# A decoder layer on one core: the context split into fp16 halves ahead of its turning, which a transposing DMA does in place of TensorE, and the fills at other steps

**Profile.** How to read it: one execution, slowest core, us unless ns; L and a number is a source line. 1 busy time by engine, 2 the same in 40 slices (tenths; PEclk the granted TensorE clock), 3 DMA queues, 4 the chain that set the end, 5 groups by cost and what they waited for, 6 DMA issues and landing times.

```text
span 915.0 us, 22741 instructions
## 1 busy us (share of the span) xinstructions
PE 715.5 (78%) x8175; PEld 407.3 (45%) x8175; DVE 647.2 (71%) x1426; ACT 539.0 (59%) x904; POOL 547.2 (60%) x708
## 2 busy tenths in 40 slices
PE   5674658789988888898888888888976885778740
PEld 3563323344434444444444444443433435778740
DVE  5659865787787787877877877878686514676674
ACT  3230302388787787787787877877863584566520
POOL 5777831264667767768676656457635373545665
PEclk9766765699999999999999999999996697999975
DMA  5000055416242453552655432533422013334442
GB/s 148 33 0 2 0 114 89 82 34 106 87 73 79 72 123 95 82 113 66 120 104 165 77 82 57 91 67 52 82 81 37 13 35 102 122 126 152 151 127 54
DMA packets 59809, 75.42 MB, mean 82 GB/s; under 512 B 7907, under 2 KB 44099, under 8 KB 59715
## 3 DMA queue, kind: packets, MB, share of 16 engines
q1 hardware_dynamic: 56642, 70.82, 34.0%
q0 software_dynamic: 3072, 3.30, 1.4%
HBM read 43.24 MB, written 20.35 MB: 69 GB/s over the span
## 4 chain that ended last, share of the span: by engine, by line
PE 50%; DVE 19%; issue 11%; POOL 10%; DVEq 3%; POOLq 2%; ACT 2%; DMA 1%; SPq 1%; ACTq 0%
PE PS L1718 14%; PE PS L1685 12%; DVE mxs L1387 11%; PE PS L1510 4%; PE PS L1701 4%; POOL G L808 4%; PE PS L1511 3%; PE PS L1512 3%; POOL rows_dram L802 2%; PE PS L1548 2%; PE PS L1590 1%; PE PS L1607 1%; PE PS L1593 1%; DVEq L1390 1%; PE PS L1678 1%
## 5 line engine op out<-in xcount | busy, mean ns | idle before, releaser
L1387 DVE TENSOR_REDUCE mxs<-PS 128x1 f32<-128x481 f32 (+1 forms) x624 | 382.6, 651 | 128.7 <-PE PS L1685 119.1
L997 ACT ACTIVATE pr<-PS 128x800 f32<-128x800 f32 (+1 forms) x384 | 310.3, 837 | 114.6 <-PE PS L1701 112.6
L1685 PE MATMUL PS<-khi,qbd 64*128 64x481 f16 (+1 forms) x576 | 194.1, 390 | 72.1 <-DVE mxs L1387 68.2
L1718 PE MATMUL PS<-pr,vs 128*18 128x200 f32 x3072 | 171.1, 341 | 0.3 <-ACT pr L997 0.3
L1701 PE MATMUL PS<-qs,ks 57*128 57x200 f16 x1536 | 165.0, 253 | 2.4 <-ACT pr L997 2.3
L1685 PEld LDWEIGHTS PS<-khi,qbd 64*128 64x128 f16 x576 | 52.1, 94 | 175.5 <-DVE mxs L1387 135.7
L727 POOL TENSOR_TENSOR klo<-exact,khi 128x361 f16<-128x361 f32 x64 | 55.9, 875 | 93.7 <-ACT exact L926 93.7
L718 POOL TENSOR_TENSOR xlo<-exact,xhi 128x512 f16<-128x512 f32 (+1 forms) x48 | 52.7, 1100 | 90.5 <-ACT exact L918 90.5
L1718 PEld LDWEIGHTS PS<-pr,vs 128*18 128x18 f32 x3072 | 71.8, 98 | 58.0 <-issue 27.0
L1701 PEld LDWEIGHTS PS<-qs,ks 57*128 57x128 f16 x1536 | 68.2, 95 | 51.9 <-issue 31.2
L1510 PE MATMUL PS<-xT,wcur 128*128 128x128 f16 x320 | 57.4, 223 | 11.1 <-issue 9.8
(11 more groups left out here) (238 smaller groups left out, 1470.6 us busy)
## 6 DMA issues: line engine op xcount, KB each, us to landing
ks<-k_dram SPq DMA_DIRECT2D x192, 90.2 KB
ct<-in_ctx SPq DMA_DIRECT2D x16, 704.0 KB
wcur<-W_all SPq DMA_DIRECT2D x40, 256.0 KB
k_dram<-khi SPq DMA_DIRECT2D x16, 361.0 KB, 3.1
k_dram<-klo SPq DMA_DIRECT2D x16, 361.0 KB, 4.2
xt<-rows_dram SPq DMA_DIRECT2D x40, 64.0 KB, 2.0
eo_dram<-eo SPq DMA_DIRECT2D x40, 64.0 KB
wst<-in_L_ffn_Wg SPq DMA_DIRECT2D x8, 256.0 KB, 2.7
```

The lines of the kernel that those rows point to most:

```text
L997: nc.scalar.activation(pr[u % 4][0:w, :, :, :].rearrange("p g h q -> p g (h q)"), score[h][0:w], ACT.Exp, scale=SCALE).then_inc(exp_done, 1)
L1387: nc.vector.reduce_max(mxs[s][:, tile, c:c + 1], mxp[unit_slot(s, unit)][:, 0:CHW[c]], AXL.X)\
L1685: nc.tensor.matmul(dst, rows, khi[s][half, keys], start=True, stop=True).then_inc(mx_filled, 1)
L1718: last = nc.tensor.matmul(pvp[32 * c:32 * c + 2 * VW, 2 * N * h:2 * N * (h + 1)], vs[s][:, place:place + 2, :].rearrange("p g i -> p (g i) ...
```

**Starting point.**

- time, median of 3 (lowest, highest): 916.27 us (916.19, 916.81)
- profiled execution: time, span: 916.97 us, 915.0 us
- busy PE / DVE / ACT / POOL: 715.5 / 647.2 / 539.0 / 547.2 us
- mean busy share of 16 DMA engines in a phase: 0.45
- granted TensorE clock, 180 to 660 us: 1.00

**Computes.**

```python
def _L0_xattn_ref(q, k, v, qln_g, qln_b, kvln_g, kvln_b, Wq, Wk, Wv, Wg, bg, Wo):
    qn = _layernorm(q, qln_g, qln_b)
    q_ = qn @ Wq.T
    kk = _layernorm(k, kvln_g, kvln_b) @ Wk.T
    vv = _layernorm(v, kvln_g, kvln_b) @ Wv.T
...
    scores = jnp.einsum('bqhd,bkhd->bhqk', qh, kh) / np.sqrt(DHEAD)
    attn = jax.nn.softmax(scores, axis=-1)
    y = jnp.einsum('bhqk,bkhd->bqhd', attn, vh).reshape(b, lq, d)
    g = jax.nn.sigmoid(qn @ Wg.T + bg)
    return y * g @ Wo.T
```

**Patch.**

- POOL scales the normalized context in place in `ct`, casts it to fp16 (`xr[:, 0]`), and subtracts to get the low half (`xr[:, 1]`), in the normalization itself.
- One `dma_start_transpose` per batch on the SP queue turns both halves (128 partitions x 3072 fp16) into `xh`. It waits for the normalization and for the last V fill that reads the buffer. It is issued at the start of a phase for the batch after next.
- The fills T0 to T2 (TensorE), their two copies each (ACT) and the low halves of the context (POOL) are gone.
- K, V, Y, G and O stand in odd steps only; the routing fills of the last-but-one phase move by up to one step.
- The SP program is written out for all phases in place of a loop.

```diff
-FILLS = {1: "T0", 3: "T1", 5: "T2", 6: "Y0", 7: "K0", 9: "K1", 11: "K2", 12: "K3",
-         15: "G0", 18: "O0", 19: "V0", 22: "V1", 23: "V2"}
+FILLS = {3: "Y0", 5: "K0", 7: "K1", 9: "K2", 11: "K3", 13: "G0", 15: "O0", 17: "V0", 19: "V1", 21: "V2"}
...
-ROUTING = {1: "X0", 3: "X1", 5: "X2", 8: "L0", 13: "P0"}
+ROUTING = {1: "X0", 2: "X1", 4: "X2", 7: "L0", 12: "P0"}
...
-        xn = sb("xn", [P, KT, P], stack=early)
+        xr = sb("xr", [P, 2, KT, P], F16, early)
...
+            def turn_context(batch):
+
+                n, s = num(batch), batch[1]
+                sp.wait_ge(ctx_normed, n + 1)
+                if not isinstance(n, int) or n > 1:
+                    sp.wait_ge(w_filled, w_at("V2", n - 2) + 1)
+                sp.dma_start_transpose(xh[s][:, :, :].rearrange("p a (t k) -> p (a t) k", k=P),
+                                       xr[:, :, :, :].rearrange("p a t c -> p (a t c)")).then_inc(turned[s], 16)
...
             load_context((0, 1))
+            turn_context((0, 0))
             load_context((1, 0))
+            turn_context((0, 1))
...
             def phase(batch, has):
+                if "A" in has and (not isinstance(batch[0], int) or num(batch) >= 0):
+                    turn_context(later(batch, 2))
                 if staged(batch) is not None:
                     load_expert(staged(batch))
...
-            phases(sp, phase, peeled=8)
+            phases(sp, phase, peeled=B)
...
                 if not isinstance(n, int) or n > 0:
-                    pool.wait_ge(w_filled, w_at("T2", n - 1) + 1)
-                nc.gpsimd.tensor_tensor(xn[:, :, :], ct[s][:, :, :], widen(csm[:, 1, :], P, P), ALU.mult)\
-                  .then_inc(ctx_normed, 1)
+                    pool.wait_ge(turned[1 - s], 16 * (batch[0] + s))
+                nc.gpsimd.tensor_tensor(ct[s][:, :, :], ct[s][:, :, :], widen(csm[:, 1, :], P, P), ALU.mult)
+                pool.drain()
+                nc.gpsimd.tensor_copy(xr[:, 0, :, :], ct[s][:, :, :])
+                pool.drain()
+                nc.gpsimd.tensor_tensor(xr[:, 1, :, :], ct[s][:, :, :], xr[:, 0, :, :], ALU.subtract).then_inc(ctx_normed, 1)
...
-            low_context((0, 0))
             norm_context((0, 1))
...
-            low_context((0, 1))
             norm_context((1, 0))
...
-                if kind == "T":
-                    w = min(4 * P, S - 4 * P * k)
-                    cols = slice(4 * P * k, 4 * P * k + w)
+                if kind == "K":
                     if k == 0:
                         wait_past(act, klo_done, KC * n)
-                    nc.scalar.activation(xhi[s][:, cols], wk[:, 0:w], ACT.Copy)
-                    nc.scalar.activation(exact[:, cols], wk[:, 0:w], ACT.Copy).then_inc(w_read, 1)
...
-                if kind == "T":
-                    if k == 0:
-                        pe.wait_ge(ctx_normed, n + 1)
-                    for i in range(4 * k, min(4 * k + 4, KT)):
-                        w = P if i < KT - 1 else LAST
-                        last = nc.tensor.transpose(wk[:, P * (i - 4 * k):P * (i - 4 * k) + w], xn[0:w, i, :], ident[0:w, 0:w])
                 if kind == "K":
                     if k == 0:
-                        pe.wait_ge(xlo_done, TF * (n + 1))
+                        pe.wait_ge(turned[s], 16 * (batch[0] + 1))
                     cols = slice(KCW * k, KCW * k + KCW)
-                    last = split_product(wk[:, 0:KCW], WkTg[0][:, :], WkTg[1][:, :], xhi[s][:, cols], xlo[s][:, cols], True)
+                    last = split_product(wk[:, 0:KCW], WkTg[0][:, :], WkTg[1][:, :], xh[s][:, 0, cols], xh[s][:, 1, cols], True)
```

More of the change, by code:

```diff
@@ L45 @@
 CONTEXT_AT = 8
-FILLS = {1: "T0", 3: "T1", 5: "T2", 6: "Y0", 7: "K0", 9: "K1", 11: "K2", 12: "K3",
-         15: "G0", 18: "O0", 19: "V0", 22: "V1", 23: "V2"}
-ROUTING = {1: "X0", 3: "X1", 5: "X2", 8: "L0", 13: "P0"}
-STAGE_OF = {"T": "A", "K": "A", "V": "B", "Y": "D", "G": "D", "O": "D", "X": "R", "L": "R", "P": "R"}
+FILLS = {3: "Y0", 5: "K0", 7: "K1", 9: "K2", 11: "K3", 13: "G0", 15: "O0", 17: "V0", 19: "V1", 21: "V2"}
+ROUTING = {1: "X0", 2: "X1", 4: "X2", 7: "L0", 12: "P0"}
+STAGE_OF = {"K": "A", "V": "B", "Y": "D", "G": "D", "O": "D", "X": "R", "L": "R", "P": "R"}
 AHEAD = {"A": 2, "B": 1, "C": 0, "D": -1, "R": 0}
@@ L89, in mx_units @@
     return found + [(2, k) for k in range(first(u), first(u + 1)) if "A" in has]
-X_FILLS = ("T0", "T1", "T2")
 K_FILLS = ("K0", "K1", "K2", "K3")
 def prepared(name, n):
-    return isinstance(n, int) and (n == 0 and name in X_FILLS + K_FILLS or n == 1 and name in X_FILLS)
+    return isinstance(n, int) and n == 0 and name in K_FILLS
 def wait_past(eng, semaphore, value):
@@ L162, in decoder_layer @@
     UNIT += [(RT - 1, c) for c in range(CH)]
-    TF = -(-KT // 4)
     KC = 4
@@ L370, in decoder_layer @@
         expert_of = sb("expert_of", [1, NT], U32, mid)
-        MID = KT * P * 4 + 4 * S + 4 * 2 * S + 8 * KT * 14
+        MID = 2 * KT * P * 4 + 4 * S + 4 * S + 8 * KT * 14
         used = [4 * SPLIT * N, 4 * SPLIT * D, 4 * B * E * 3, 8 * SPLIT * E * E, 12 * B, 2 * (B + 2) * E, 12 * SPLIT * E, 24 * B,
@@ L377, in decoder_layer @@
         early = ExitStack()
-        xn = sb("xn", [P, KT, P], stack=early)
+        xr = sb("xr", [P, 2, KT, P], F16, early)
         exact = sb("exact", [P, S], stack=early)
-        xhi, xlo, khi, klo = ([sb(n + "0", [P, S], F16, early)] for n in ("xhi", "xlo", "khi", "klo"))
+        xh = [sb("xh0", [P, 2, KT * P], F16, early)]
+        khi, klo = ([sb(n + "0", [P, S], F16, early)] for n in ("khi", "klo"))
         cstat = [sb(f"cstat{i}", [P, KT, 6], stack=early) for i in range(2)]
@@ L390, in decoder_layer @@
         ks = [sb(f"ks{i}", [P, HG, KT * P], F16, early) for i in range(2)]
-        for part, n in ((xhi, "xhi"), (xlo, "xlo"), (khi, "khi"), (klo, "klo")):
+        xh.append(sb("xh1", [P, 2, KT * P], F16, early))
+        for part, n in ((khi, "khi"), (klo, "klo")):
             part.append(sb(n + "1", [P, S], F16, early))
@@ L435, in decoder_layer @@
         ctx_stats, ctx_normed = sem("ctx_stats"), sem("ctx_normed")
-        xlo_done, khi_done, klo_done = sem("xlo_done"), sem("khi_done"), sem("klo_done")
+        khi_done, klo_done = sem("khi_done"), sem("klo_done")
+        turned = [sem(f"turned{i}") for i in range(2)]
         planes_set, qrest_done = sem("planes_set"), sem("qrest_done")
@@ L710, in place_max @@
                                         ALU.mult).then_inc(qs_done, 1)
[L712 to L719, removed]
             def low_keys(batch):
@@ L824, in phase @@
                     token_moments(1 + 2 * TB, BLOCKS[0])
-                if "A" in has and not prepared("T0", num(later(batch, 2))):
-                    low_context(later(batch, 2))
                 if "D" in has:
@@ L911, in read_work @@
                 act.wait_ge(w_filled, w_at(name, n) + 1)
-                if kind == "T":
-                    w = min(4 * P, S - 4 * P * k)
-                    cols = slice(4 * P * k, 4 * P * k + w)
+                if kind == "K":
                     if k == 0:
                         wait_past(act, klo_done, KC * n)
-                    nc.scalar.activation(xhi[s][:, cols], wk[:, 0:w], ACT.Copy)
-                    nc.scalar.activation(exact[:, cols], wk[:, 0:w], ACT.Copy).then_inc(w_read, 1)
-                if kind == "K":
-                    if k == 0:
                         wait_past(act, mx_filled, UNITS * (n - 1))
@@ L961, in _ @@
             pre.taken(act, "bias")
-            for name in X_FILLS:
-                read_work(name, (0, 0))
             for g in range(-(-B // 3)):
@@ L974, in _ @@
                 copy_block("gT", k)
-            for name in X_FILLS:
-                read_work(name, (0, 1))
             for name, k in staggered("qnT", "Q"):
@@ L999, in phase @@
                     name = fill_at(u, has)
-                    if name and name[0] in "TKVGX":
+                    if name and name[0] in "KVGX":
                         other = later(batch, AHEAD[STAGE_OF[name[0]]])
@@ L1557, in fill_work @@
                         keys = slice(P * i, P * i + w)
-                        last = split_product(wk[0:w, P * (i - 4 * k):P * (i - 4 * k) + P], xhi[s][:, keys], xlo[s][:, keys],
+                        last = split_product(wk[0:w, P * (i - 4 * k):P * (i - 4 * k) + P], xh[s][:, 0, keys], xh[s][:, 1, keys],
                                              WvTg[0][:, :], WvTg[1][:, :], True)
@@ L1621, in _ @@
               .then_inc(pre.filled_sem, 1)
-            for name in X_FILLS:
-                fill_work(name, (0, 0))
             for k in range(TB):
@@ L1628, in _ @@
                 if name == "kv":
+                    if b == 0:
+                        pe.wait_ge(consts_done, 1)
                     pe.wait_ge(k_done, b // BPB + 1)
@@ L1649, in _ @@
                     project_block(name, k, aWo[:, :], arow["bo"][:, :])
-            for name in X_FILLS:
-                fill_work(name, (0, 1))
```

**After the run.** Slower: a run takes 1.2% more time than it did.

| | before | after |
|---|---|---|
| time, median of 5 (lowest, highest) | 916.27 us (916.10, 917.84) | 925.74 us (923.74, 929.72) |
| ratio after / before, 95% interval | | 1.0115 (1.0097 to 1.0134) |
| profiled execution: time, span | 916.97, 915.0 us | 929.72, 928.0 us |
| busy PE / DVE / ACT / POOL | 715.5 / 647.2 / 539.0 / 547.2 us | 702.2 / 651.3 / 496.0 / 567.7 us |

The profiled execution of after is the slowest of its five, 13.0 us longer in its span than before, where the medians differ by 9.5. The work went where it was meant to: PE is 13 us less busy, ACT 43 less, POOL 20 more. The time did not follow.

What follows compares the result with a forecast made beforehand. TensorE and VectorE paced the kernel before; after the change POOL's loop would, the scores waiting for the normalization. Steady periods +4, prologue -3, last batch and tail -3 sum to -2 us: likeliest 914 us, range 901 to 934.

Steps and rivals of the forecast that it cites:

- +4 us in 13 steady periods: Steady stage: POOL's longer normalization makes the next scores wait for qs, +0.3 us in each of 13 periods, +4 us.
- -3 in the prologue: Prologue: the second context's transposes and copies leave the chain, saving 5.0 us; the longer first normalization gives back 2.
- -3 in the last batch and the tail: End of kernel: the last batch with transposes, with no normalization behind it, and the tail save 3 us.
- PE alone would run near 34: Steady stage: without POOL's limit, TensorE would repeat a batch in near 34 us, against 36.11 before.
- POOL's loop: Steady stage: about 16.8 us from batch start to last klo plus 19.65 to qs, a period of about 36.4 us.
- The strongest way to the other side: Between normalization and K0: transposing DMA takes over 10 us; at 12, each period grows 2 us, time 940; no separate chance.

**Why the prediction was wrong.**

The forecast was 914 us, slightly faster, by a sum of three parts: +4 us in 13 steady periods (one per batch), -3 in the prologue, -3 in the last batch and the tail. Measured: 925.74 us against 916.27.

The terms, once more: a phase of one batch has 24 steps, and a "fill" is a piece of side work that TensorE does in one of them, K for keys, V for values, T for the transposes that the change removes. "klo" are the low halves of the keys and "qs" the placed queries; POOL makes both, and the scores of the next batch need qs.

**The main cause.** The transposes' saving was real and was taken back by the new places of the fills. With POOL relieved of 6 us of work per batch (the changed kernel without the subtraction of the mean and that of the low half), the old places gave a period of 34.87 us and a time of 899.9, the new ones 36.05 and 921.3; the kernel before has 36.11. So the change without its new places is worth 1.24 us per period and the new places cost 1.18. The kernel before was not run with POOL relieved; its POOL had 1.9 us to spare. In the kernel before, the new places of G, O and V alone cost 1.69 us per period, 939.4 us for 915.3, of which up to 0.8 are a wait of TensorE for the shared bank that the changed kernel doesn't have.

How: TensorE computes max units and VectorE reduces them through two buffers, so neither can run far ahead. In an odd step TensorE also has the value product; a V fill beside it leaves VectorE idle for 1.2 to 1.4 us. The new places (steps 17, 19, 21) do this three times a batch, the old ones (19, 22, 23) twice: V1 stood in an even step and left VectorE idle for 0.45 us. In the even step behind such a fill TensorE waits for VectorE. From 340 to 560 us it waited 29.4 us for the maxima with POOL relieved and the new places, 22.8 with the old: 1.2 us per batch, the size of the difference between the periods. The changed kernel itself waited 28.6 us, the kernel before 18.3. The two kernels differ in the steps of all fills; that it is the V fills that count is read from these stretches, no run moved them alone.

**Step that failed: "PE alone would run near 34".** The prediction took the moved fills as free, and took the full busy time of the transposes (2.04 us) as period. Both were wrong: with POOL away it ran at 36.05 us with the new places, and at 34.87 with the old. At the old places TensorE was 1.8 us less busy per period than before (30.15 for 31.97) but waited 0.6 us more for VectorE, which leaves the 1.24. It was seen that VectorE and TensorE pace each other, but not asked what each step would hold after the move.

**POOL's loop: right in kind, near in size, and not alone.** The prediction had the longer normalization make the next scores wait for qs, with 16.8 us from a batch's first scores to its last klo, 19.65 from there to qs, and a period of 36.4. Measured were 17.3 and 18.8 us and a shortest common period of 36.2: two misses that nearly cancel. The cast took 1.46 for 1.8 and the subtraction 3.10 for 3.5. But qs was complete only 0.1 us before the scores, and taking POOL's 6 us away shortened the period only to 36.05: POOL's loop and the placement nearly tie. That 36.2 came close to the forecast 36.4 thus doesn't bear out the 34 below it. POOL's loop alone showed in the first period, where the scores waited 0.95 us for qs (37.14 us; 35.84 with POOL relieved). Its larger effect is that the old places can't be had with it: with the fills back and POOL's work complete, the last klo comes 22.0 us behind the first scores, the next scores wait 2.6 us for qs, the period is 40.9 us and the kernel takes 971.8 us.

**What the steady stage lost beyond that** was not in the sum at all: five of the 13 periods of the profiled execution are 0.9 to 1.1 us longer than 36.24, with the granted clock at 0.50 for some 3 us; 4.7 of the 8.2 us by which the 13 periods grew. What decides in which period it falls is open: in the one before, with the same idle stretches of TensorE (0.58 and 0.89 us), it did not fall. POOL's work and the places don't decide it alone: with POOL relieved there were three such periods at the new places and one at the old.

**The prologue: its saving did not show, and its sign is open.** The sum took the second context's transposes and their copies as 5 us on the chain, less 2 for the longer normalization; for the 2 no row was given. They did leave the chain, but the chain there ran through VectorE and POOL beside it. The first exponentials came at 181.20 us for 177.82 before, but at 176.06 in the kernel with POOL relieved from the fourth context on, which has the same prologue, with a higher granted clock (0.78 for 0.50 from 150 to 160 us). Moving the new POOL work of the prologue elsewhere changed the time by nothing measurable (924.8 us).

**The first batch lost 2.4 us, and that goes with the places too.** From the first exponentials to the first batch's last tile the changed kernel took 32.3 us against 29.9. All five traced kernels with the new places of the V fills took 32.3 to 33.9 us for this, all four with the old ones 29.1 to 29.9, whatever POOL did. TensorE's granted clock is at its lower level at the start of this stretch in the five with the new places; how much of the loss is the clock's isn't separated.

**The last batch and the tail**: expected -3, a term with no row behind it. The last period with transposes (before) took 35.53 us, after the change 36.06: +0.5, for the new places stand there too. Behind it the profiled execution gained 1.0.

**The strongest way to the other side**, a transposing DMA of over 10 us, did not happen: it lands 5.5 us after issue. It mattered only where the normalization was pushed later: with qs made first, K0 waited up to 3.6 us for it, and the kernel took 985.4 us. The time thus ended on the slow side by a way that the prediction had not named.

Not tried: writing out the SP program, which came with the change, by itself; it and the DMA's traffic are also in the kernel that took 899.9 us, so neither can be the main cause. Not tried either: a placement that keeps K3 early but puts V fills in even steps, which these runs suggest.

**What to carry to other kernels.**

Where two engines hand work to each other through two buffers, the busy time of either doesn't give the period: write down what each step holds for both before moving work between steps. Here a heavy fill left the other engine idle for 1.2 to 1.4 us in a step that was already heavy, and for 0.45 us in a light one. A saving on one engine is worth only what the next limit leaves of it: of 1.8 us less work on TensorE 1.24 reached the period. Two limits lay within 0.2 us of each other here, POOL's loop and the placement; the transposing DMA landed 4.4 us before it was needed, and single edits ran into one or the other. To tell apart limits that tie, take work out of one until it has clear slack, and only then compare the other.

**What the runs showed of the hardware.**

**A VectorE instruction can stand behind a POOL instruction for all its length.** In the prologue four small `tensor_scalar` instructions of VectorE (128x32) took 0.66 us before, 0.23 us each, with POOL idle beside them. After, they took 4.91 us, 1.30 us each, beside four additions of POOL of 1.26 us each. And `qrest`, four `tensor_tensor` with both inputs in SBUF, took 6.45 us before, 10.02 after, and 6.69 when POOL's cast and subtraction stood elsewhere. Timelines of after, VectorE and POOL side by side:

```profile
32.34 4.91 DVE L1118 TENSOR_SCALAR xW<-xWT,kvg 128x32 f32<-128x32 f32 x4
```
```profile
32.30 4.92 POOL L757 TENSOR_TENSOR KVH<-KVH,arow_beta 100x512 f32<-100x512 f32 x4
```
```profile
112.98 10.02 DVE L1214 TENSOR_TENSOR qrest<-qhi,headmask 128x256 f16<-128x256 f16 x4
```
```profile
115.14 2.75 POOL L688 TENSOR_TENSOR ct<-ct,csm 128x1536 f32<-128x1536 f32 x1
118.03 1.47 POOL L690 CAST xr<-ct 128x1536 f16<-128x1536 f32 x1
119.64 3.09 POOL L692 TENSOR_TENSOR xr<-ct,xr 128x1536 f16<-128x1536 f32 x1
```

VectorE ends its four `qrest` at 123.00, 0.3 us behind POOL's last row (122.73). The Trainium skill, page "SBUF — State Buffer", section "Who interferes with whom", says that a VectorE instruction with two SBUF inputs contends with a GpSimd instruction that reads SBUF, and that the one issued second waits for the whole of the other; the trace agrees for `qrest`, whose instructions took 1.7 to 3.3 us each beside POOL's 2.75, 1.47 and 3.09. In the steady stage VectorE's reductions read PSUM and show none of it: 651 ns before, 650 after.

**The transposing DMA.** 0.79 MB (128 x 3072 fp16) land 5.5 us after issue, 143 GB/s by these two numbers, and the SP queue is held 3.6 us. The Trainium skill, page "DMA: Bandwidth & Descriptors", section "Latency and other measured facts", gives 261 GB/s for a transposing DMA of one kernel; here the whole way from issue to landing is slower, and the measurement decides. Its packets are small: with it those under 512 B rose from 7,907 to 57,570 in the whole kernel.

**The clock after a wait.** Where the scores waited 2.6 us for qs, TensorE was granted 0.50, the lower of its two levels (1.2 of 2.4 GHz), for the next 6 us and 0.65 for the 6 us behind; together with the later steps of the fills such a wait of 2.6 us came with a period 4.7 us longer than the changed kernel's 36.2. A wait of 0.95 us for qs, in the first period of the changed kernel, was followed by no fall of the clock.
